# Global maxima of the next batch issued beside the local attention of the present one, in a fused two-layer block kernel

## The chip, the cores and the metric

The kernel runs on one core of one Trainium2 chip, as one program and one launch. The metric is device time in microseconds, of which a profiled execution gives the span of the core's work. TensorE (matmuls, and transposes as matmuls) writes to PSUM, whose eight banks hold 128 partitions x 512 fp32 each; VectorE (DVE), ScalarE (ACT), GpSimd (POOL) and SyncE (SP, which issues most DMAs) have an in-order queue each and meet through semaphores.

## The reference

x has 8 batches of 512 tokens of 128 features; two layers follow one another, each an attention and a feed-forward part with adaptive normalisation. Layer 0 has a recurrent attention (its state is scanned over time) and eight experts, of which two are taken for each token. Layer 1, which the change touches, computes this:

```
x = x + pos_emb                                   # 16 heads of 8 features
local: softmax(w w^T * scale) w                   # windows of 64 tokens
comp  = conv(x, stride 4) -> 64 tokens;  gt = [comp, global_memory]   # 128 tokens
glob: softmax(x gt^T * scale) gt                  # all 512 tokens against 128
mix = sigmoid([local, glob] @ gate_w + gate_b)
out = (mix * local + (1 - mix) * glob) @ out_w + out_b
x   = x + ga * out ;  h = layernorm(x) * (1 + cb) + sb
gout = h @ Wgate ; top 2 of 8 experts by token    # then the experts of layer 1
```

## The kernel before

The stages follow one another: the recurrent stage of layer 0 (`recurrent_rows`), its experts, the attention of layer 1 (`attention_rows`), its experts, and the last sum. Only the two attention stages are touched. All operands are fp32.

**Order.** In each attention stage every engine runs its own `step(i, ...)`, where i counts batches. A step works on batch i (`units`), finishes batch i-1 (`prev`: mixing, projection, residual, second normalisation, routing) and prepares batch i+1 (`nxt`: input, transposes, convolution). The orders are written out by hand for each engine; the semaphores count events over all batches. The first and the last step or steps are written out, the middle ones are in a loop (`eng.Fori`) of two steps a turn.

**One batch in layer 1.** The 16 heads are four groups (`NHG`) of four; a group's features are 32 partitions. TensorE's matmuls on one group use 32 of its rows, so four groups can be in the array together. (1) `score_global`: 16 matmuls (4 token tiles x 4 groups) into a ring of six banks (`RING`); `max_global` on VectorE takes the maximum of each bank (`maxg`). (2) `max_T` turns the maxima, `less_max_global` (ScalarE, L1395) negates them. (3) For each of the four heads r of a group: `again_global` computes the products again, keys on partitions, in banks 0 to 3, and adds the negative maximum with a second matmul; `exps` on ScalarE; `attend_global` accumulates values in bank 6 and sums in bank 7. Between these stand `score_local` and `max_local` (8 units, banks 4 and 5). (4) `max_T` on the local maxima, `less_max_local`, `again_local` twice with `exps`, `attend_local` twice (64 instructions of 17 columns each, banks 4, 5 and then 6, 7), `norm_local`, `turn_out` (bank 0), `mixed_T`. (5) In the next step `gate`, `gate_tanh`, `difference` (GpSimd), `mix`, `project` (bank 6), `residual`, normalisation (GpSimd), `modulate`, transposes of h2 (bank 4), `logits` (bank 1), `router` and `place` (VectorE), `rank` (TensorE), `scatter` (GpSimd, eight indirect DMAs).

**Where the maxima stand.** VectorE's step begins with the second `norm_local` of batch i-1 and all sixteen `max_global` of batch i. TensorE's step begins with the first scores of batch i, `turn_out` of batch i-1, `local_values`, `global_values`, `gate` and the rest of the scores; then it waits for all sixteen maxima before `max_T`. So the scores and maxima of a batch stand after the local part of the batch before, which ends its step with `attend_local`, `turn_out` and `rank`.

## Time and profile before

| | us |
|---|---|
| median of 3 runs | 1670.3 (1667.21 to 1675.65) |
| the profiled execution, its own time | 1672.45 |
| its span | 1670.6 |
| TensorE busy (matmul) | 1293.1 (77%) |
| VectorE busy | 878.5 (53%) |
| GpSimd busy | 594.8 (36%) |
| ScalarE busy | 492.3 (29%) |
| granted TensorE clock, mean over the span | 0.826 |

The table says which engine has most to do over the whole span, not what a stage waits for. The recurrent stage runs to about 530 us, layer 0's experts to about 700, the attention of layer 1 from there to about 1345, and its experts to 1640. The granted clock is a share of full speed: 1.00 is 2.4 GHz, 0.50 is 1.2 GHz, and a value between is a stretch that holds both.

### The profile page before, as it was taken

The numbers are of one execution on the slowest core, as the hardware profiler recorded it, in microseconds if no ns is written. First come the engines' busy times: TensorE is split into PE (matmuls) and PEld (weight loads), VectorE is DVE, ScalarE is ACT, GpSimd is POOL, SyncE is SP. The second block draws the span as 40 slices with busy tenths as digits, with TensorE's granted clock in tenths as the row PEclk, the third lists the DMA queues.
The fourth block names the chain that finished last, engine by engine and source line by source line (L and its number), as shares of the span: only waits on it lengthen the run. The fifth ranks groups of instructions, "written<-read, shape, count | busy, mean of one in ns | idle before, by whom it ended". The sixth has DMA issues, their size and how long they took to land. (4 is left out here: it accounts for less than half of the span.)

```text
span 1670.6 us, 25845 instructions
## 1 busy us (share of the span) xinstructions
PE 1293.1 (77%) x7540; PEld 767.3 (46%) x7541; DVE 878.5 (53%) x2161; ACT 492.3 (29%) x1080; POOL 594.8 (36%) x628
## 2 busy tenths in 40 slices
PE   2767786777764599769889889888988269999991
PEld 1334444444443256436466454636645135555551
DVE  3466787788664222244545445454443336566565
ACT  0222222222221255413313132231322024443441
POOL 1345565555444245522323324323331302222221
PEclk9899898888875699968868677777866579999996
DMA  6001101101111432211101010110000051111105
GB/s 244 19 0 37 49 20 53 34 27 45 32 42 35 171 106 76 70 35 41 47 14 47 15 47 20 55 45 16 27 14 28 25 164 39 32 32 38 32 21 162
DMA packets 93985, 85.73 MB, mean 51 GB/s; under 512 B 10265, under 2 KB 85402, under 8 KB 92970
## 3 DMA queue, kind: packets, MB, share of 16 engines
q1 hardware_dynamic: 84922, 65.93, 12.8%
q0 software_dynamic: 8704, 17.97, 3.3%
q8 instruction: 54, 0.88, 0.2%
q10 hardware_dynamic: 256, 0.53, 0.1%
q14 instruction: 49, 0.40, 0.1%
HBM read 55.93 MB, written 30.07 MB: 51 GB/s over the span
## 5 line engine op out<-in xcount | busy, mean ns | idle before, releaser
L1050 POOL DMA_INDIRECT slots<-pay,slot x128 | 129.7, 1013 | 225.5 <-DVE slot L562 175.5
L1556 PE MATMUL bank<-consts,region 128*128 128x128 f32 x512 | 84.9, 317 | 103.5 <-POOL region L1087 103.4
L1666 PE MATMUL bank<-wgl,rows 128*128 x288 | 138.4, 603 | 12.4 <-ACT rows L1278 11.9
L1065 POOL DMA_INDIRECT y<-region,xin x80 | 76.6, 957 | 199.1 <-ACT region L1295 178.5
L1556 PEld LDWEIGHTS bank<-consts,region 128*128 128x128 f32 x512 | 75.1, 222 | 148.2 <-POOL region L1087 133.5
L1087 POOL TENSOR_TENSOR region<-region 128x512 f32<-128x512 f32 x64 | 83.1, 1299 | 147.8 <-DVE region L767 132.7
L1278 ACT ACTIVATE rows<-bank 128x256 f32<-128x256 f32 x216 | 80.9, 382 | 100.9 <-PE bank L1660 99.8
L1065 POOL DMA_INDIRECT y<-hh,region x64 | 61.4, 959 | 123.7 <-ACT hh L1295 109.0
L1411 ACT ACTIVATE w0uv<-bank 128x512 f32<-128x512 f32 x128 | 66.1, 602 | 124.4 <-PE bank L1825 124.4
L627 DVE TENSOR_TENSOR rows<-bank,w0uv 128x512 f32<-128x512 f32 x72 | 49.7, 691 | 97.9 <-PE bank L1666 88.9
L1861 PE MATMUL bank<-values_l,w0uv 64*128 64x17 f32 x1024 | 91.4, 328 | 3.4 <-ACT gtT L1380 3.4
L1861 PEld LDWEIGHTS bank<-values_l,w0uv 64*128 64x128 f32 x1024 | 89.8, 272 | 5.7 <-issue 5.0
L901 DVE TENSOR_REDUCE rows<-bank 128x4 f32<-128x512 f32 x128 | 79.5, 683 | 23.1 <-PE bank L1792 22.7
L908 DVE TENSOR_REDUCE maxl<-bank 128x8 f32<-128x512 f32 x64 | 41.2, 686 | 95.7 <-PE bank L1803 95.1
L1660 PEld LDWEIGHTS bank<-consts,rows 128*128 128x128 f32 x432 | 57.6, 142 | 73.6 <-issue 50.4
L619 DVE TENSOR_TENSOR rows<-region,bank 128x256 f32<-128x256 f32 x72 | 30.3, 421 | 114.8 <-ACT region L1283 107.3
L1660 PE MATMUL bank<-consts,rows 128*128 128x128 f32 x432 | 80.5, 275 | 5.7 <-DVE rows L630 5.7
L1214 ACT ACTIVATE region<-bank 128x512 f32<-128x512 f32 x64 | 38.3, 598 | 155.2 <-PE bank L1548 155.2
L1652 PE MATMUL bank<-w0uv,rows 128*128 x144 | 78.1, 629 | 2.9 <-issue 1.8
L1666 PEld LDWEIGHTS bank<-wgl,rows 128*128 128x128 f32 x288 | 49.6, 192 | 51.6 <-issue 51.6
L1652 PE MATMUL bank<-w,rows 128*128 x144 | 66.6, 606 | 0.8 <-ACT rows L1274 0.8
L613 DVE TENSOR_TENSOR rows<-bank,b 128x512 f32<-128x512 f32 x72 | 49.7, 690 | 17.2 <-PE bank L1652 17.2
(308 smaller groups left out, 2673.0 us busy)
## 6 DMA issues: line engine op xcount, KB each, us to landing
xin<-slots SPq DMA_DIRECT2D x80, 65.0 KB
region<-slots SPq DMA_DIRECT2D x64, 65.0 KB, 1.9
mrow<-mods SPq DMA_DIRECT2D x16, 256.0 KB, 4.4
xres<-x SPq DMA_DIRECT2D x16, 256.0 KB, 2.3
wgl<-in_wgl SPq DMA_DIRECT2D x1, 4096.0 KB, 13.9
rows<-y SPq DMA_DIRECT2D x8, 512.0 KB, 4.0
wgl<-y SPq DMA_DIRECT2D x8, 512.0 KB, 7.5
wgl<-in_x SPq DMA_DIRECT2D x8, 256.0 KB, 3.0
```

Source lines behind the costliest of these rows:

```text
L613: V.tensor_tensor(bS[:, k, :], bank[k][:, :], b12[:, bass.ds(ex_of[h][k], 1), :].squeeze(1), ALU.add).then_inc(m("s"), 1)
L901: V.tensor_reduce(maxg[:, t, g * QD:g * QD + HG], bank[RING[n % 6]].rearrange("p (h k) -> p h k", h=HG), axis=AX, op=ALU.max).then_inc(S[" ...
L1050: p.indirect_dma_start(io["slots"], bass.IndirectOffsetOnAxis(ap=slot[:, k, t:t + 1], axis=0), pay[:, k, t, :], None).then_inc(S["scattere ...
L1065: p.indirect_dma_start(io["y"], bass.IndirectOffsetOnAxis(ap=xins[par][:, h, k, P + 1:P + 2].bitcast(U32), axis=0), bYs[par][:, h, k, :], ...
L1087: G_.tensor_tensor(pr[:, j % 2, :], st[:, j % 2, :], rS[:, j % 2, :], ALU.mult).then_inc(S["a_pr"], 1)
L1278: A.activation(bT[:, k, :], bank[5 + k % 2][:, 0:2 * P], ACT.Copy).then_inc(m(s_out), 1)
L1411: A.activation(expT[k % 2][:, g, :], bank[g], ACT.Exp, scale=SCALE).then_inc(S["c_exp"], 1)
L1556: ins = M(bank[7][:, tile(t)], pr[:, j % 2, tile(t)], center, start=(j == 0 and t == 0), stop=(j == DH - 1 and t == NT - 1), skip_group_ch ...
L1652: M(bank[k][:, :], bxT[:, h % 2, tile(k)], w, start=True, stop=True).then_inc(m("up"), 1)
L1660: ins = nc.tensor.transpose(bank[5 + k % 2][:, tile(c)], src[:, k, tile(c)], ident)
L1666: ins = M(bank[k][:, :], bT[:, k, tile(c)], wgl[:, bass.ds(ex_of[h][k], 1), c, :].squeeze(1), start=c == 0, stop=c == FC - 1)
L1861: ins = M(bank[4 + 2 * l + w][:, o:o + 2 * DH + 1], expT_l[l][w * WIN:(w + 1) * WIN, t, h, :, :].rearrange("p k q -> p (k q)"), values_l[w ...
```

## The change

It does the following.

1. `max_global` and `score_global` of batch i+1 move into step i, among `again_local` and `attend_local` of batch i. Those of batch 0 stand ahead of step 0. The step then begins with `max_T`.
2. The ring of six banks becomes banks 4 and 5 in an order written out (`BANK_G`, `BANK_L`); `attend_local` writes banks 6, 7 and then 0, 1 (`VALUES_BANK`), is cut in two halves by t, and `turn_out`, `project`, `front_T`, the transposed global values and the logits change banks.
3. `turn_out` of the second half, `local_values`, `global_values`, `rank`, `gate`, `front_T` and `compress` now stand in the first half of TensorE's step. The router's second half, `place`, `rank` and `scatter` of batch b stand a step later (`prev2`), and the stage has one more step.
4. Both attention stages lose their loops: all steps are written out.

```diff
-        RING = (2, 3, 4, 5, 0, 1)
+        BANK_G = (4, 5, 4, 5, 4, 5, 4, 5, 5, 4, 5, 4, 4, 5, 4, 5)
+        BANK_L = (4, 5, 4, 5, 4, 5, 5, 4)
+        VALUES_BANK = (6, 0)
...
-            front(0, 0)
-            step(0, 0, True, False, True)
-            with eng.Fori(0, NB // 2 - 1) as g:
-                step(g * 2 + 1, 1, True, True, True)
-                step(g * 2 + 2, 0, True, True, True)
-            step(NB - 1, 1, True, True, False)
-            step(NB, 0, False, True, False)
+            front()
+            for i in range(NB + 2):
+                step(i, i % 2, i < NB, 1 <= i <= NB, i + 1 < NB, i >= 2)
...
-            step(2, 0, True, True, True, True)
-            with eng.Fori(1, NB // 2 - 1) as g:
-                step(g * 2 + 1, 1, True, True, True, True)
-                step(g * 2 + 2, 0, True, True, True, True)
+            for b in range(2, NB - 1):
+                step(b, b % 2, True, True, True, True)
```

VectorE's step of layer 1:

```diff
+                if nxt:
+                    add_front(i + 1, q)
+                    stats_front(i + 1, q)
+                if units:
+                    max_local(i, 0)
+                    max_local(i, 1)
+                if prev2:
+                    router(1, i - 2, 0.0, 1)
+                    place(1, i - 2)
+                if units:
+                    max_local(i, 2)
+                    max_local(i, 3)
                 if prev:
                     mix(b, q)
                 if units:
+                    max_local(i, 4)
+                    max_local(i, 5)
+                if nxt:
+                    positions(i + 1, q)
+                if units:
+                    max_local(i, 6)
                 if prev:
                     residual(b, q)
                 if units:
+                    max_local(i, 7)
+                if nxt:
+                    global_keys(i + 1, q)
+                if units:
+                    norm_global(i, p)
+                if nxt:
+                    for n in range(8):
+                        max_global(i + 1, n)
+                if prev:
+                    modulate(b, q)
+                if nxt:
+                    max_global(i + 1, 8)
+                    max_global(i + 1, 9)
                 if units:
                     norm_local(i, 0, not prev)
+                if nxt:
+                    for n in range(10, SG):
+                        max_global(i + 1, n)
+                if units:
+                    norm_local(i, 1, False)
                 if prev:
                     router(1, b, 0.0, 0)
```

TensorE's step, with the waits that a score has now:

```diff
+                    if b:
+                        t_.wait_ge(S["c_neg"], (b - 1) * NEG_STEPS + NEG_STEPS)
+                elif n == 1:
+                    t_.wait_ge(S["c_comp"], b + 1)
+                elif n == 9 and prev:
+                    t_.wait_ge(S["c_h2T"], b - 1)
+                elif n == 13 and b:
+                    t_.wait_ge(S["c_nev"], (b - 1) * 4 + 2)
+                else:
+                    last = max(w for w in range(n) if BANK_G[w] == BANK_G[n])
+                    t_.wait_ge(S["c_mx"], b * UNITS + last + 1)
...
                 if units:
+                    t_.wait_ge(S["c_mx"], i * UNITS + SG)
+                    max_T(i, maxg, bank[7], SG)
+                    again_global(i, p, 0, False)
                 if prev:
                     turn_out(b, 1)
                 if units:
+                    if prev2:
+                        t_.wait_ge(S["r1"], (i - 2) * R_STEPS[1] + 1)
+                    local_values(i, p)
                     global_values(i)
+                    t_.wait_ge(S["c_neg"], i * NEG_STEPS + 1)
+                    again_global(i, p, 0, True)
+                    score_local(i, p, 0, nxt)
+                    score_local(i, p, 1, nxt)
+                if prev2:
+                    rank(1, i - 2)
+                if prev:
+                    gate(b, q)
+                if units:
+                    again_global(i, p, 1, False)
+                    again_global(i, p, 1, True)
+                    score_local(i, p, 2, nxt)
+                    score_local(i, p, 3, nxt)
+                    if prev:
+                        t_.wait_ge(S["c_tm"], b + 1)
+                    if prev2:
+                        t_.wait_ge(S["q_f"], (i - 2 + NB) * Q_STEPS + Q_STEPS)
+                    attend_global(i, 0)
+                    again_global(i, p, 2, False)
+                    again_global(i, p, 2, True)
+                    score_local(i, p, 4, nxt)
+                    score_local(i, p, 5, nxt)
+                if nxt:
+                    t_.wait_ge(S["c_mx"], i * UNITS + SG + 5)
+                    front_T(i + 1)
+                if units:
+                    attend_global(i, 1)
+                    again_global(i, p, 3, False)
+                    again_global(i, p, 3, True)
+                    score_local(i, p, 6, nxt)
+                    score_local(i, p, 7, nxt)
                 if prev:
                     if units:
+                        t_.wait_ge(S["c_mx"], i * UNITS + SG + 7)
                     t_.wait_ge(S["c_owg"], 2 * b + 2)
                     t_.wait_ge(S["c_oT"], b + 1)
+                    project(bank[5], oT, 1).then_inc(S["c_proj"], 1)
+                if units:
+                    attend_global(i, 2)
+                    max_T(i, maxl, bank[4], UNITS)
+                if nxt:
                     if prev:
                         t_.wait_ge(S["c_x"], b + 1)
+                    compress(i + 1, q)
+                if units:
+                    attend_global(i, 3)
+                    again_local(i, p, 0)
+                if nxt:
+                    score_global(i + 1, q, 0, prev)
+                    score_global(i + 1, q, 1, prev)
+                if units:
+                    again_local(i, p, 1)
+                if nxt:
+                    score_global(i + 1, q, 2, prev)
+                    score_global(i + 1, q, 3, prev)
+                if units:
+                    t_.wait_ge(S["c_ng"], i + 1)
+                    attend_local(i, 0, 0)
+                if nxt:
+                    score_global(i + 1, q, 4, prev)
+                    score_global(i + 1, q, 5, prev)
+                if units:
+                    attend_local(i, 0, 1)
+                if nxt:
+                    score_global(i + 1, q, 6, prev)
+                    score_global(i + 1, q, 7, prev)
                 if prev:
+                    if nxt:
+                        t_.wait_ge(S["c_mx"], (i + 1) * UNITS + 7)
+                    elif units:
                         t_.wait_ge(S["c_neg"], i * NEG_STEPS + NEG_STEPS)
                     t_.wait_ge(S["c_h2"], 2 * b + 2)
                     transposes(bank[4], h2).then_inc(S["c_h2p"], 1)
+                if nxt:
+                    score_global(i + 1, q, 8, prev)
+                if units:
+                    attend_local(i, 1, 0)
+                if nxt:
+                    score_global(i + 1, q, 9, prev)
+                    score_global(i + 1, q, 10, prev)
+                if units:
+                    attend_local(i, 1, 1)
+                if nxt:
+                    score_global(i + 1, q, 11, prev)
+                    t_.wait_ge(S["c_mx"], (i + 1) * UNITS + 11)
+                if units:
+                    turn_out(i, 0)
+                if nxt:
+                    score_global(i + 1, q, 12, prev)
...
+                if nxt:
+                    score_global(i + 1, q, 13, prev)
+                    score_global(i + 1, q, 14, prev)
+                    score_global(i + 1, q, 15, prev)
```

ScalarE's and GpSimd's steps follow: ScalarE negates the maxima first, then copies the values, then `mixed_T`, the first exponentials, `gate_tanh` and the router's exponential; GpSimd does `norm_front`, `gated_out`, `difference`, then the scatter of batch i-2, and only then the second normalisation of batch i-1.

## Rows read from the trace of the kernel before

**Rows 1.** Busy time by engine in one steady step of the attention stage

```profile
core 0: us, PE busy (x) PEld busy (x) DVE busy (x) ACT busy (x) POOL busy (x), PEclk, DMA share, GB/s
944.00:1016.00 72.00, 65.16 (x561) 38.29 (x560) 35.82 (x95) 20.67 (x42) 24.41 (x27) 0.74 0.12 35
```

**Rows 2.** Timeline of ScalarE, the negated maxima: start us, us, instruction [idle before]

```profile
739.63 0.60 ACT L1395 ACTIVATE rows<-bank 128x512 f32<-128x512 f32 x1 [9.49 <-PE bank L1811]
...
799.42 0.60 ACT L1395 ACTIVATE rows<-bank 128x512 f32<-128x512 f32 x1 [6.68 <-PE bank L1811]
...
872.09 0.60 ACT L1395 ACTIVATE rows<-bank 128x512 f32<-128x512 f32 x1 [6.68 <-PE bank L1811]
...
1231.12 0.60 ACT L1395 ACTIVATE rows<-bank 128x512 f32<-128x512 f32 x1 [6.75 <-PE bank L1811]
```

**Rows 3.** Timeline of TensorE, one round of the global part, and front_T

```profile
886.51 1.14 PE L1821 MATMUL bank<-hT,rows 32*128 32x512 f32 x8
...
887.48 1.03 PE L1825 MATMUL bank<-rows,pick_g 32*128 32x512 f32 x8
...
888.44 1.11 PE L1803 MATMUL bank<-region,hT 32*64 32x256 f32 x16
...
889.48 1.07 PE L1849 MATMUL bank<-w0uv,values_g 128*32 128x512 f32 x8
...
890.36 1.04 PE L1851 MATMUL bank<-w0uv,ones_g 128*32 128x512 f32 x8
...
898.59 0.66 PE L1476 MATMUL bank<-consts,w0d 128*128 128x128 f32 x4
```

**Rows 4.** Timeline of TensorE, local values, logits and turned output

```profile
982.44 4.37 PE L1861 MATMUL bank<-values_l,w0uv 64*128 64x17 f32 x64 [0.51 <-ACT gtT L1380]
...
986.74 1.88 PE L1488 MATMUL bank<-gatec,rows 128*128 128x8 f32 x8
...
988.55 7.01 PE L1861 MATMUL bank<-values_l,w0uv 64*128 64x17 f32 x64
...
995.50 1.97 PE L1872 MATMUL bank<-consts,hh 128*64 128x128 f32 x8
```

**Rows 5.** TensorE in stretches of 2 us: busy (instructions), granted clock, DMA share, GB/s

```profile
986.00:988.00 2.00, 2.00 (x14) 0.50 0.00 0
...
1012.00:1014.00 2.00, 0.36 (x1) 0.67 0.07 23
```

**Rows 6.** Timeline, gate, the last eight maxima and the turned maxima

```profile
1006.70 1.13 PE L1878 MATMUL bank<-w0d,gwT 128*128 128x512 f32 x2
...
1009.90 4.98 DVE L901 TENSOR_REDUCE rows<-bank 128x4 f32<-128x512 f32 x8 [0.51 <-PE bank L1792]
...
1014.94 1.11 PE L1811 MATMUL bank<-consts,rows 128*128 128x128 f32 x4 [2.58 <-DVE rows L901]
```

**Rows 7.** Timeline, first scores and maxima of batch 0

```profile
726.14 2.09 PE L1792 MATMUL bank<-rows,hT 32*128 32x512 f32 x8 [1.13 <-DVE rows L895]
...
728.38 9.98 DVE L901 TENSOR_REDUCE rows<-bank 128x4 f32<-128x512 f32 x16 [2.29 <-PE bank L1792]
```

**Rows 8.** Timeline, first of projection, residual, first product of modulate

```profile
876.94 0.49 PE L1481 MATMUL bank<-owg,w0d 128*128 128x128 f32 x2
...
880.89 0.69 DVE L946 TENSOR_TENSOR x<-x,bank 128x512 f32<-128x512 f32 x1 [2.53 <-PE bank L1483]
...
895.62 0.68 DVE L953 TENSOR_TENSOR pay<-xh,mrow 128x512 f32<-128x512 f32 x1
```

**Rows 9.** Timeline of VectorE after place, with and without a jump back

```profile
928.83 0.36 DVE L926 RECIPROCAL recl<-bank 128x32 f32<-128x32 f32 x1 [3.23 <-issue]
...
1000.85 0.36 DVE L926 RECIPROCAL recl<-bank 128x32 f32<-128x32 f32 x1 [0.27 <-DVE slot L562]
```

**Rows 10.** Timeline of ScalarE, recurrent stage, first copy of two neighbouring steps

```profile
262.83 0.60 ACT L1218 ACTIVATE wgl<-bank 128x512 f32<-128x512 f32 x1 [6.38 <-PE bank L1556]
...
320.99 0.60 ACT L1218 ACTIVATE wgl<-bank 128x512 f32<-128x512 f32 x1 [6.38 <-PE bank L1556]
```

**Rows 11.** Timeline of TensorE, logits of the last batch

```profile
1318.56 1.87 PE L1488 MATMUL bank<-gatec,rows 128*128 128x8 f32 x8 [0.69 <-ACT rows L1453]
```

More of the change, by code:

```diff
@@ L945, in residual @@
                 v.wait_ge(S["c_proj"], b + 1)
-                V.tensor_tensor(Xf, Xf, bank[6], ALU.add).then_inc(S["c_x"], 1)
+                V.tensor_tensor(Xf, Xf, bank[5], ALU.add).then_inc(S["c_x"], 1)
                 v.wait_ge(S["c_x"], b + 1)
@@ L1010, in _ @@
             v.wait_ge(S["prep_v"], MASKS)
-            attention_rows(v, front, step)
+            front()
+            for n in range(SG):
+                max_global(0, n)
+            attention_rows(v, lambda: None, step)
             tables(1)
@@ L1764, in compress, with local_values @@
                 ins.then_inc(S["c_conv"], 1)
-            def local_values(b, p, first):
-                if not first:
-                    t_.wait_ge(S["c_nl"], b * 4)
+            def local_values(b, p):
                 for t in range(NT):
@@ L1798, in score_local @@
                     t_.wait_ge(S["c_xm"], b * HG + HG)
-                t_.wait_ge(S["c_mx"], b * UNITS + SG - 1 + m)
+                    t_.wait_ge(S["c_va"], b * VA_STEPS + VA_STEPS)
+                elif m == 1:
+                    if b:
+                        t_.wait_ge(S["c_nev"], b * 4)
+                elif m == 7 and nxt:
+                    t_.wait_ge(S["c_hT"], b + 2)
+                else:
+                    last = max(w for w in range(m) if BANK_L[w] == BANK_L[m])
+                    t_.wait_ge(S["c_mx"], b * UNITS + SG + last + 1)
                 for t in range(2):
@@ L1879, in gate, with front, step @@
                 M(bank[6], gwT[:, 1, :], lgT[q][:, 0, :], start=False, stop=True).then_inc(S["c_gate"], 1)
-            def front(b, p):
-                front_T(b)
-                compress(b, p)
-            def step(i, p, units, prev, nxt):
+            def front():
+                front_T(0)
+                compress(0, 0)
+                for n in range(SG):
+                    score_global(0, 0, n, False)
+            def step(i, p, units, prev, nxt, prev2):
                 b, q = i - 1, 1 - p
                 if units:
-                    for n in range(4):
-                        score_global(i, p, n, not prev)
+                    t_.wait_ge(S["c_mx"], i * UNITS + SG)
+                    max_T(i, maxg, bank[7], SG)
+                    again_global(i, p, 0, False)
                 if prev:
@@ L1900, in step @@
-                    gate(b, q)
-                if units:
-                    for n in range(8, SG):
-                        score_global(i, p, n, not prev)
-                    t_.wait_ge(S["c_va"], i * VA_STEPS + VA_STEPS)
-                    max_T(i, maxg, bank[7], SG)
-                    again_global(i, p, 0)
-                    score_local(i, p, 0)
-                    score_local(i, p, 1)
-                if prev:
+                        t_.wait_ge(S["c_mx"], i * UNITS + SG + 7)
                     t_.wait_ge(S["c_owg"], 2 * b + 2)
```

239 lines of the change are left out of this document (88 added, 151 removed).

## The prediction, made before the changed kernel was run

> **What bounds the kernel now.** I read the busy time by stage first. In the steady part of the layer 1 attention TensorE is busy 65 of 72 us, VectorE 36, ScalarE 21 and GpSimd 24, and TensorE's mean granted clock is only 0.74 [rows 1]. So the stage hangs on TensorE's in-order queue and on that clock. Then I read one operation that occurs once a batch, the negated maxima (L1395): its starts give the length of a step. Batch 0 to 1 takes 59.8 us, 1 to 2 takes 72.7, and 1 to 7 takes 431.7, so 71.95 a step [rows 2]. In the global part TensorE runs without a gap at full clock: one round of four heads is 0.97 (products again) + 0.96 (bias) + 1.04 (two local scores) + 0.88 + 0.97 (values, sums) = 4.82 us [rows 3]. After it come the local values, 4.30 us for the first half at full clock and 6.95 for the second at half clock (0.50), with the router's logits between them [rows 4, 5]. Last comes the serial piece that the change is aimed at: sixteen maxima at 0.62 us each on VectorE, with TensorE mostly waiting and then 2.58 us idle before it may turn the maxima [rows 6].
>
> **The change part by part.** A step is walked from the end of maximum 15 (0) to the end of the next maximum 15. The durations are rows; the sums are my estimates from them.
>
> *TensorE's work.* Removed: nothing. Added: nothing. But score_global is issued otherwise. Before, the matmuls of four row groups followed one another and a quad cost about 0.97 us, as the quads of [rows 3] do. Now two banks alternate, so they go in ten small groups (0-1, 2-3, 4-5, 6-7, 8, 9-10, 11, 12, 13-14, 15), each between matmuls that use the same rows of the array. What does such a group cost? At least half a quad a pair (sum 3.9 us, no growth), at most as much as a quad. I take 0.93, because two local scores of two row groups already last 1.04 [rows 3], no less than a quad. So 9.3 for 3.9, and a step's matmuls grow from about 49.3 to 54.6 us at full clock. At half clock eight score instructions last 2.09 [rows 7], so a group costs some 1.75.
>
> *First half of a step, to the last attend_global.* The present order needs about 27.7 us: from 870.9, which is 1.2 before the negation at 872.09 [rows 2], to front_T's start at 898.6 [rows 3]. To it are added turn_out (1.1 at full clock, 1.97 at half [rows 4]), local_values and global_values (0.9 to 1.5), rank (0.6 to 1.0), gate (1.92 [rows 6]), front_T and compress (1.8): 6.3 to 8.2 us. All of it but the last 1.8 and most of turn_out lay beside the maxima, for nothing. New waits: attend_global(0) waits for place of batch i-2. Behind it stands all of TensorE's queue. VectorE has by then norm_local 1.3, router 2.5, add_front and statistics 3.6, two maxima 1.3, then a wait for ScalarE's exponential behind gate_tanh behind gate, the weights 1.2 and place 2.8, and is through at 16.1, while TensorE is ready at 14.0: 2.1 idle. project now waits for local maximum 6, and max_T for maximum 7, which stands on VectorE behind residual: project 3.3, residual with its statistics 2.0, maximum 0.65 [rows 8], of which attend_global(2) hides 1.9; 1.1 idle in all. Result: attend_global(3) ends at 36.7 instead of 27.7 + 1. One or two short low stretches of the clock may add 1.
>
> *Second half.* again_local 0 and 1 with the exponentials between them and two score groups: 6.8 (8.7 before, with front_T's and compress' share gone). First local values with two groups: 5.1. Then groups 6-7, and a new wait: h2's transposes stand behind maxima 6 and 7 and modulate's two products, 2 x 0.65 + 2 x 0.69 [rows 8] = 2.7 idle, with the rest of TensorE's queue behind them. Then 1.1 for h2, 1.7, 3.5, 1.8, 3.5, 1.7 (score groups and the halves of the second local values at half clock), turn_out 2.0, group 12 1.7, logits 1.8, the last groups and maxima with their round trips 4.9. Together 6.8 + 5.1 + 1.8 + 2.7 + 23.7 = 40.1; the half clock begins some 5 us into the local values, as now. Step: 36.7 + 1 + 40.1 = 77.8, I take 78 (74 to 82). The maxima's 10 us are indeed gone from VectorE's chain: it has 36 us of work in 78. They come back as ten groups on TensorE (9.3 to 17 us) and as 6 to 8 us of work that had lain beside them.
>
> *Clock.* In the present kernel it falls when the local values (17 columns) have run for 3 us: 0.50 at 986 [rows 5]; it also falls under maxima paced by VectorE (0.67 at 1012, after scores of one row group at a time) [rows 5]. The new second half alternates just these two kinds. So I put it at half clock from there to the dense work of the next step, some 35 us a step, as much as now.
>
> *Written-out loops.* At each jump back of the attention loop VectorE's next operation comes 3.23 us late with no releaser, against 0.27 in the step without a jump [rows 9]. Two jumps: -6.4 us, already in the sum, since 71.95 includes them and 78 doesn't. The recurrent stage has one jump, between its steps 4 and 5; its squares come 58.16 us apart there [rows 10], as in the next step: 0. The Trainium skill ("Runtime: NRT & Kernel Launch", Instruction fetch mechanics) says a taken branch out of the fetched window forces a fetch before execution goes on, and that straight code is fetched ahead. By that rule alone all three jumps would cost and 9.7 would be saved; the recurrent rows show one that doesn't. More code for all engines I cost at 0 (bounds 0 to +5; the written-out steps of the present kernel show no stalls).
>
> *Bank changes, the other queues.* Routing's bank 6, mixed_T from bank 5 and compress' wait for c_x change no duration. GpSimd's scatter moves a step later and off the way of difference; its queue has 24 us of work [rows 1]. SP's loads wait for the same events. 0, covered by the step's length.
>
> *Ends.* Front: batch 0's maxima stand alone with two banks. Before, 9.98 us for 16 [rows 7], after 2.2 for the first scores. Now a bank's turn is a score (1.9 at half clock, 1.0 at full) plus 0.8 for maximum and signals; eight turns of 2.7, and more where 7-8 and 11-12 share a bank: about 23 us at half clock, 16 at full, against 12.3. +10.7 (+4 to +12). Step 0 lacks the work of a batch before: 63 against 59.8. Step 1 lacks place: 75.5. Tail: step 7 has no next scores, but its longer first half, then gate, projection, and one GpSimd norm behind eight scatters; I get logits of the last batch over 90.5 us after the last maximum, and the present kernel has them over at 1320.4, 90.5 after 1229.9, the end of maximum 15 before the negation at 1231.12 [rows 2, 11]. 0 (-8 to +8).
>
> **Sum.** 63 + 75.5 + 5 x 78 = 528.5 against 491.5 [rows 2]: +37. Front +10.7. Against the profiled execution's 1672.45: 1720. The median of before lies 2.15 lower than that execution, so 1718.
>
> **The rivals.** *A, the clock stays high.* If the denser mix of scores and local values keeps the full clock, the walk gives 34.7 + 30 = 65 for a step, 66 with a little loss; 52 + 63 + 5 x 66 = 445, -46.5, front +6: about 1630. For it: TensorE is nowhere idle for long any more, and the clock was full in the whole dense global part. Against it: the clock fell at 1012 and at 986 though TensorE counted as busy [rows 5]. The Trainium skill ("TensorE: Matmul & The Clock Gate", Part 1) says low clock is the default and sustained activity lifts it; by that rule filling TensorE's idle time speaks for this rival. It decides when less than some 15 of the 35 slow microseconds remain.
> *B, small groups are cheap.* If a pair costs half a quad, TensorE's path loses 5 us a step at full clock and 8 at half, with half of it taken again by waits for maxima: steps of 72 to 74, total 1675 to 1690. Or the two rivals in part: a step of 71 gives 480, with the front's +10.7 the time of now. For it: tiles of different rows do run together. Against it: the neighbours use the same rows.
> *C, more waits.* On both ping-pong banks a late VectorE holds TensorE, which has everything behind it. A further 4 us a step gives 1745.
> *D, it does not overlap at all* is the same as C with 8 us: 1770; nothing in the orders enforces it.
>
> **How the numbers follow.** Chances: my forecast (steps of 75 to 81, 1695 to 1740) 0.45; B and mixtures 0.22 (half of them between 1662 and 1679); A 0.25; C and D 0.08. The forecast is mine because the sum of TensorE's work and the order of its queue are plain, the clock is not. Likeliest case's own range 1695 to 1740; 1635 to 1742 leaves out about 2 in 10. Slower by over 0.5% (the least that a measurement of this kernel can tell from none): 0.62; within: 0.10; faster: 0.28.
>
> **What would show it.** The starts of the negated maxima: 78 us apart (66 would be A, 72 B). Granted clock in steady steps 0.75 (A: over 0.9). TensorE busy about 70 of 78. TensorE idle 2 us before the first attend_global and 2.7 before h2's transposes. Front's maxima over 20 us. Wrong it would be if ten score groups cost under 6 us a step together, if the clock holds through the local values, or if first half and second half overlap where I let TensorE wait.

## The result, and the profile after

The changed kernel takes 1773.2 us (median of 10 runs, 1766.2 to 1777.3) against 1671.0 us of the kernel before: a ratio of 1.0616, 95% interval 1.0594 to 1.0639. It is slower, as forecast, but by some 102 us and not by 48. The profiled execution has a span of 1772.2 us against 1670.6, so 101.6 us are to be found.

The page of the changed kernel, a line each of its parts 1 (busy us, share of the span, instructions) and 4 (the chain that ended last, share of the span by engine):

```profile
PE 1388.8 (78%) x7540; PEld 782.7 (44%) x7541; DVE 892.8 (50%) x2161; ACT 491.3 (28%) x1080; POOL 601.2 (34%) x628
...
PE 49%; DVE 4%; issue 4%; POOL 1%; DMA 1%; SPq 1%; ACT 1%; POOLq 0%; ACTq 0%; DVEq 0%
```

TensorE has 96 us more to be busy with (1388.8 for 1293.1), with the same 7540 matmuls. In the chain of the kernel before, TensorE's share was 15%, because the chain followed back no further than the last stage; here it runs back through the attention stage, and TensorE has 49 of its some 61%.

The negated maxima (L1406, before L1395), which mark the steps as in [rows 2]:

```profile
749.28 0.60 ACT L1406 ACTIVATE rows<-bank 128x512 f32<-128x512 f32 x1 [26.62 <-PE bank L1832]
...
815.28 0.60 ACT L1406 ACTIVATE rows<-bank 128x512 f32<-128x512 f32 x1 [6.97 <-PE bank L1832]
...
894.57 0.60 ACT L1406 ACTIVATE rows<-bank 128x512 f32<-128x512 f32 x1 [9.84 <-PE bank L1832]
...
983.10 0.60 ACT L1406 ACTIVATE rows<-bank 128x512 f32<-128x512 f32 x1 [9.85 <-PE bank L1832]
...
1068.49 0.60 ACT L1406 ACTIVATE rows<-bank 128x512 f32<-128x512 f32 x1 [9.85 <-PE bank L1832]
...
1324.61 0.60 ACT L1406 ACTIVATE rows<-bank 128x512 f32<-128x512 f32 x1 [9.85 <-PE bank L1832]
```

So the steps last 66.0, 79.3, 88.5 and then four times 85.4 us: 575.3 from the first to the last, against 491.5 [rows 2]. The whole difference falls into five pieces:

| piece | before | after | difference |
|---|---|---|---|
| start to the compressed keys of batch 0 | 725.1 | 722.3 | -2.7 |
| from there to the first negation (scores and maxima of batch 0) | 14.6 | 26.9 | +12.4 |
| seven steps | 491.5 | 575.3 | +83.8 |
| last negation to the first transpose of layer 1's experts | 114.1 | 121.0 | +7.0 |
| experts and end | 325.4 | 326.6 | +1.2 |

One steady step by engine, the answer to [rows 1]:

```profile
core 0: us, PE busy (x) PEld busy (x) DVE busy (x) ACT busy (x) POOL busy (x), PEclk, DMA share, GB/s
1068.00:1154.00 86.00, 76.81 (x564) 40.16 (x565) 38.36 (x96) 20.77 (x43) 25.23 (x27) 0.72 0.10 29
```

86 us with a mean granted clock of 0.72, against 72 us with 0.74. Since the clock has two levels, 1.2 and 2.4 GHz, that is (1 - 0.72) x 2 x 86 = 48 us of half clock a step against (1 - 0.74) x 2 x 72 = 37. VectorE, ScalarE and GpSimd do much what they did (38, 21 and 25 us for 36, 21 and 24); TensorE is busy 77 us for 65.

The first half of that step, timeline (start us, us, instruction, idle before it). L1832 are the turned maxima, L1872 is attend_global, L1491 and L1496 are matmuls that follow a local maximum, L1866 the first matmuls of the second half:

```profile
1067.37 1.09 PE L1832 MATMUL bank<-consts,rows 128*128 128x128 f32 x4 [0.88 <-DVE rows L894]
...
1084.62 1.93 PE L1872 MATMUL bank<-w0uv,values_g 128*32 128x512 f32 x8 [3.17 <-issue]
...
1091.67 0.66 PE L1491 MATMUL bank<-consts,w0d 128*128 128x128 f32 x4 [0.79 <-DVE maxl L901]
...
1097.94 0.49 PE L1496 MATMUL bank<-owg,w0d 128*128 128x128 f32 x2 [0.79 <-DVE maxl L901]
...
1106.27 1.07 PE L1872 MATMUL bank<-w0uv,values_g 128*32 128x512 f32 x8
...
1108.12 1.12 PE L1866 MATMUL bank<-region,hT 32*64 32x256 f32 x32
```

From the turned maxima to the last attend_global's end it is 40.8 us (1067.4 to 1108.1); the same stretch was 27.7 and 30.7 in two steps of the kernel before. The longest idle time, 3.17 us, is that for place; behind two of the local maxima (VectorE, L901) TensorE stands 0.79 us each.

The second half, the same columns. L1805 are global scores of the next batch (x4 is a pair of scores, x2 a single one), L1884 local values, L1491 the transposes of h2:

```profile
1114.48 1.13 PE L1805 MATMUL bank<-rows,wsh 32*128 32x512 f32 x4
...
1115.54 1.96 PE L1884 MATMUL bank<-values_l,w0uv 64*128 64x17 f32 x32
...
1118.76 3.60 PE L1884 MATMUL bank<-values_l,w0uv 64*128 64x17 f32 x32
...
1122.29 2.08 PE L1805 MATMUL bank<-rows,wsh 32*128 32x512 f32 x4
...
1127.15 1.09 PE L1491 MATMUL bank<-consts,pay 128*128 128x128 f32 x4 [2.79 <-DVE pay L948]
...
1128.17 2.07 PE L1805 MATMUL bank<-rows,wsh 32*128 32x512 f32 x2
...
1130.17 3.60 PE L1884 MATMUL bank<-values_l,w0uv 64*128 64x17 f32 x32
...
1133.70 2.07 PE L1805 MATMUL bank<-rows,wsh 32*128 32x512 f32 x4
...
1135.71 3.60 PE L1884 MATMUL bank<-values_l,w0uv 64*128 64x17 f32 x32
```

This is what carries the case. A pair of scores holds TensorE for 1.06 us at full clock (1114.48 to 1115.54) and for 2.01 at half (1133.70 to 1135.71), and a single score at half clock holds it for 2.00 too (1128.17 to 1130.17). From 1118.8 on all is at half clock, and but for the wait for h2 and two waits of under 0.9 us at the end TensorE goes from one to the next: the half of the local values takes 1.89 at full clock and 3.53 at half. The four groups after them, not shown, last 2.07 or 2.08 as well. Four scores of four row groups in a row took 2.09 at half clock in the kernel before [rows 7], no more than a single one here. The ten groups hold TensorE for some 17.4 us together; in a step of the kernel before the same sixteen scores held it for some 7 (x8 are four scores):

```profile
998.38 2.09 PE L1792 MATMUL bank<-rows,hT 32*128 32x512 f32 x8
...
1005.42 1.35 PE L1792 MATMUL bank<-rows,hT 32*128 32x512 f32 x8
...
1008.62 3.75 PE L1792 MATMUL bank<-rows,hT 32*128 32x512 f32 x16
```

The 10 us of maxima on VectorE are hidden indeed, but TensorE's queue has hardly a hole left to hide the scores in.

### The profile page after: what moved, and what is told of

The parts are those of the page before. It is cut to its first block, busy times and chain, and to the rows that moved or that the text cites. A ratio compares the mean times of both kernels' runs of the same rounds, so it can differ in the third digit from the quotient of the medians.

```text
span 1772.2 us, 23834 instructions
## 1 busy us (share of the span) xinstructions
PE 1388.8 (78%) x7540; PEld 782.7 (44%) x7541; DVE 892.8 (50%) x2161; ACT 491.3 (28%) x1080; POOL 601.2 (34%) x628
## 4 chain that ended last, share of the span: by engine, by line
PE 49%; DVE 4%; issue 4%; POOL 1%; DMA 1%; SPq 1%; ACT 1%; POOLq 0%; ACTq 0%; DVEq 0%
PE bank L1805 8%; PE bank L1681 7%; PE bank L1884 6%; PE bank L1667 3%; PE bank L1847 3%; PE bank L1872 2%; PE bank L1691 2%; PE bank L1874 2%; PE bank L1824 2%; PE bank L1839 2%; PE bank L1866 2%; PE bank L1895 2%; PE bank L1675 2%; DVE rows L894 1%; PE bank L1860 1%
## 5 line engine op out<-in xcount | busy, mean ns | idle before, releaser
L894 DVE TENSOR_REDUCE rows<-bank 128x4 f32<-128x512 f32 x128 | 84.5, 687 | 199.0 <-PE bank L1805 198.8
L1058 POOL DMA_INDIRECT slots<-pay,slot x128 | 137.5, 1074 | 120.4 <-issue 96.2
L1038 POOL TENSOR_SCALAR vepsf<-mvf 128x4 f32<-128x4 f32 x16 | 9.7, 607 | 371.3 <-DVE mvf L481 361.3
L1095 POOL TENSOR_TENSOR region<-region 128x512 f32<-128x512 f32 x64 | 83.8, 1310 | 140.2 <-DVE region L760 110.8
L1884 PEld LDWEIGHTS bank<-values_l,w0uv 64*128 64x128 f32 x1024 | 99.4, 295 | 34.4 <-issue 34.4
L1884 PE MATMUL bank<-values_l,w0uv 64*128 64x17 f32 x1024 | 102.6, 347 | 0.0
L901 DVE TENSOR_REDUCE maxl<-bank 128x8 f32<-128x512 f32 x64 | 41.9, 687 | 83.1 <-PE bank L1824 82.7
L1805 PE MATMUL bank<-rows,hT 32*128 32x512 f32 x128 | 74.1, 1010 | 7.7 <-DVE rows L894 6.6
L1805 PE MATMUL bank<-rows,wsh 32*128 32x512 f32 x128 | 72.0, 962 | 3.7 <-DVE rows L894 3.7
```

Source lines behind the costliest of these rows:

```text
L894: V.tensor_reduce(maxg[:, t, g * QD:g * QD + HG], bank[BANK_G[n]].rearrange("p (h k) -> p h k", h=HG), axis=AX, op=ALU.max).then_inc(S["c_ ...
L1058: p.indirect_dma_start(io["slots"], bass.IndirectOffsetOnAxis(ap=slot[:, k, t:t + 1], axis=0), pay[:, k, t, :], None).then_inc(S["scattere ...
L1095: G_.tensor_tensor(pr[:, j % 2, :], st[:, j % 2, :], rS[:, j % 2, :], ALU.mult).then_inc(S["a_pr"], 1)
L1805: M(bank[BANK_G[n]], xTs[p][heads(g), tile(t)], gmk[p][heads(g), :, :], start=True, stop=True).then_inc(S[f"c_S{n % 2}"], 1)
L1884: ins = M(bank[VALUES_BANK[l] + w][:, o:o + 2 * DH + 1], expT_l[l][w * WIN:(w + 1) * WIN, t, h, :, :].rearrange("p k q -> p (k q)"), value ...
```

## The experiments

Each is compared with the kernel before, in runs of the same chip: the ratio. "From the changed kernel", and other differences between two experiments, are differences of the medians. Not all ran on one chip: the kernel before took 1674.8 us beside the short scores, the early exponential, the matmuls of no use in the changed kernel and the written-out loops, 1667.9 beside four others and 1675.3 beside the last. The ratios give the same differences to within 3 us, but for the last experiment, where it is said.

**The scores' own streaming.**

```diff
-                M(bank[BANK_G[n]], xTs[p][heads(g), tile(t)], gmk[p][heads(g), :, :], start=True, stop=True)
+                M(bank[BANK_G[n]][:, 0:P], xTs[p][heads(g), tile(t)], gmk[p][heads(g), 0, :], start=True, stop=True)
```

> The changed kernel with the sixteen global scores cut to 128 of their 512 columns (the maxima are then those of other numbers; order, waits and all else stay). Theory (each group of one or two scores stands in TensorE's queue for as long as it streams, 0.95 us at full clock and 2.0 at half): three groups lose 0.65 and seven lose 1.4, so about -12 us a step, and -8 in the front; about 1680. Rival (the new waits and VectorE's turn set the pace, not the streaming): under 3 us a step, over 1750.

1688.6 us, ratio 1.0092 (1.0064 to 1.0120): 85 us from the changed kernel, where three quarters of the score columns were left out and nothing else. Its negated maxima:

```profile
736.98 0.60 ACT L1406 ACTIVATE rows<-bank 128x512 f32<-128x512 f32 x1 [16.38 <-PE bank L1832]
...
863.89 0.60 ACT L1406 ACTIVATE rows<-bank 128x512 f32<-128x512 f32 x1 [6.01 <-PE bank L1832]
...
1239.96 0.60 ACT L1406 ACTIVATE rows<-bank 128x512 f32<-128x512 f32 x1 [6.00 <-PE bank L1832]
```

The five steps between the last two rows take 75.2 us in the mean (73.1 to 76.8), for 86.0 in the changed kernel (894.57 to 1324.61): 10.8 us less. The first negation comes 12.3 us earlier. I had expected 12 and 8. A group now holds TensorE for 0.42 us at full clock and 0.72 at half, for 1.06 and 2.00, which over the ten groups is some 11 us. So the time in which a small group of scores streams is on TensorE's path almost in full. The rival, waits and VectorE's turn alone, is out. The run doesn't tell what the cutting into groups costs by itself: it takes away three quarters of what the scores would cost as quads, too.

**The bank deal alone, in the old order.** A ring of two banks in the kernel before:

```diff
-        RING = (2, 3, 4, 5, 0, 1)
+        RING = (2, 3)
...
-                if n >= 6:
-                    t_.wait_ge(S["c_mx"], b * UNITS + n - 5)
+                if n >= 2:
+                    t_.wait_ge(S["c_mx"], b * UNITS + n - 1)
```

> The kernel before, in its old order, with a ring of two banks (2 and 3) for the global scores in place of six. Theory (with two banks a maximum waits for its own score's round trip, and scores of one or two row groups at a time leave the clock low): each batch's maxima go from 10 us to 15 at full clock and 21 at half, so +6 to +11 us a step, total 1720 to 1760. Rival (two banks suffice, since the maximum of 0.62 us hides the next score): 0 to +10 us in total, and the bank deal is no part of the loss.

1764.5 us, ratio 1.0548 (1.0486 to 1.0611): +97 us with no overlap and no cut of the local part. (The waits of the first scores change with the ring, and the one for the scatter goes behind the last score; not shown in the diff.) More than the 50 to 90 that I gave it: the seven steps last 589.2 us for 491.5, so 14 more each where I had 6 to 11. Some scores (L1785) and maxima (L901) of one batch in it, and the turned maxima (L1804) after them:

```profile
1049.99 2.08 PE L1785 MATMUL bank<-rows,hT 32*128 32x512 f32 x4
...
1053.76 1.29 DVE L901 TENSOR_REDUCE rows<-bank 128x4 f32<-128x512 f32 x2
...
1056.61 1.29 DVE L901 TENSOR_REDUCE rows<-bank 128x4 f32<-128x512 f32 x2 [1.56 <-PE bank L1785]
...
1079.68 1.11 PE L1804 MATMUL bank<-consts,rows 128*128 128x128 f32 x4 [0.78 <-DVE rows L901]
```

A pair of maxima starts 2.85 us after the last pair (1053.76 to 1056.61), where six banks let them follow at 0.62 [rows 6]. The piece from the first score to the turned maxima lasts 29.7 us (1049.99 to 1079.68), for 16.6 before (998.4 to 1014.9). Its mean clock tells why two banks are dearer here than a count of round trips at full clock (columns as in the steady step above; the clock is third from the end):

```profile
1049.00:1080.00 31.00, 26.23 (x56) 10.78 (x56) 13.92 (x30) 3.02 (x8) 9.89 (x11) 0.56 0.06 18
```

Two banks let one or two scores stream at a time; the clock is at half for most of the piece (0.56), and at half clock each round trip is longer again.

**The wait for place.** On ScalarE the router's exponential goes ahead:

```diff
                     mixed_T(b, q, 1)
+                if prev2:
+                    a.wait_ge(S["r_sorted"], i - 2 + NB + 1)
+                    A.activation(ex[:, :, :], ex[:, :, :], ACT.Exp).then_inc(S["r_exp"], 1)
                 if units:
                     exps(i, 0, not prev)
                 if prev:
                     gate_tanh(b)
-                if prev2:
-                    a.wait_ge(S["r_sorted"], i - 2 + NB + 1)
-                    A.activation(ex[:, :, :], ex[:, :, :], ACT.Exp).then_inc(S["r_exp"], 1)
```

> The changed kernel with the router's exponential on ScalarE moved ahead of the first exponentials and of gate_tanh, so that the weights and place on VectorE, and the first attend_global behind them, need not wait for gate. Theory (the wait for place is on TensorE's path, 3.2 us of idle in a steady step): 2.5 to 3.5 us a step in six steps, and 1 to 2 us more each where the clock then no longer falls: -15 to -30 us. Rival (the idle time only moves to the next wait, that for the local maxima): 0 to -5 us.

1743.8 us, ratio 1.0430 (1.0384 to 1.0477): 29 us from the changed kernel, at the long end of the theory, but not by its sum. The last four steps are 3.0 to 3.4 us shorter and the one of 88.5 us 6.2, all seven together 18.9; another 13.2 come from the end of the stage (last negation to the experts' first transpose: 107.8 us for 121.0), which the theory did not name. The first attend_global of a step now waits 1.04 us for 3.17:

```profile
1155.39 1.06 PE L1872 MATMUL bank<-w0uv,values_g 128*32 128x512 f32 x8 [1.04 <-issue]
```

**The wait for h2**, on top of that edit. On VectorE modulate goes ahead of four maxima:

```diff
                 if nxt:
-                    for n in range(8):
+                    for n in range(4):
                         max_global(i + 1, n)
                 if prev:
                     modulate(b, q)
+                if nxt:
+                    for n in range(4, 8):
+                        max_global(i + 1, n)
```

> The changed kernel with the router's exponential early, as in that experiment, and with modulate on VectorE after global maximum 3 instead of 7. Theory (TensorE waits 2.8 to 3.5 us for h2's transposes behind two maxima and modulate, with all its queue behind): another -2 to -3 us a step, total 1720 to 1730. Rival (the maxima that are now later hold the next scores as long as modulate held h2): 0 to -5 us in total, 1739 to 1744.

1731.6 us, ratio 1.0361 (1.0300 to 1.0421): 12 us from the run with the early exponential, 42 from the changed kernel. That is between theory and rival, and nearer the theory: the steps are 1.6 us shorter, for 2 to 3 expected. TensorE's wait for h2 falls from 2.79 to 0.78 us:

```profile
1185.52 1.11 PE L1494 MATMUL bank<-consts,pay 128*128 128x128 f32 x4 [0.78 <-DVE rows L894]
...
1186.56 2.07 PE L1808 MATMUL bank<-rows,hT 32*128 32x512 f32 x2
...
1188.56 3.60 PE L1887 MATMUL bank<-values_l,w0uv 64*128 64x17 f32 x32
```

With both waits cut, still 60 us stay against the kernel before, and the scores hold TensorE for the same 2.00 us (1186.56 to 1188.56).

**The clock.** Matmuls of no use in the changed kernel:

```diff
+            def fill(out, p, n, cols=512):
+                for _ in range(n):
+                    M(out[:, 512 - cols:512], ident, xTs[p][:, 0:cols], start=True, stop=True, skip_group_check=True)
...
                 for h in range(H // 2):
+                    if h % 4 == 2:
+                        fill(bank[VALUES_BANK[l]], b % 2, 1, 240)
...
+                    fill(bank[6], p, 3)
                     if prev2:
                         t_.wait_ge(S["q_f"], (i - 2 + NB) * Q_STEPS + Q_STEPS)
...
                         t_.wait_ge(S["c_mx"], (i + 1) * UNITS + 7)
+                        fill(bank[4], p, 3)
```

> The changed kernel with matmuls of no use added on TensorE where it waits and among the local values: three of 512 columns ahead of the wait for place, three ahead of the wait for h2, and one of 240 columns for every eight matmuls' pairs of the local values (eight a step). At full clock they take some 5 us in all where TensorE waits anyway and 3 us among the local values. Theory (over half of the second half's length is the half clock): clock over 0.9 in the stage, steps of 68 to 74 us instead of 85.4, total 1660 to 1700. Rival (length comes from waits and order, the clock matters little): steps of 88 or more, total over 1790.

1831.8 us, ratio 1.0951 (1.0895 to 1.1006): +58 us. From the second on the steps last 90.6 to 93.7 us, which is the rival's number, but the run doesn't settle the question, since the clock did not stay high (mean 0.76 for 0.70 between 850 and 1250 us). TensorE's busy time and granted clock, in four stretches:

```profile
core 0: us, PE busy (x), PEclk, DMA share, GB/s
1146.00:1148.00 2.00, 2.00 (x25) 1.00 0.04 8
1150.00:1152.00 2.00, 2.00 (x10) 0.50 0.00 0
1166.00:1168.00 2.00, 2.00 (x14) 1.00 0.90 267
1172.00:1174.00 2.00, 2.00 (x9) 0.50 0.00 0
```

It fell at the local values in spite of the short matmuls among them, rose once after the dense ones ahead of h2, and fell again at the next local values. The two sets of three did not fare alike:

```profile
1116.07 1.06 PE L1872 MATMUL bank<-w0uv,values_g 128*32 128x512 f32 x8 [0.45 <-DVE slot L555]
...
1160.21 5.47 PE L1879 MATMUL bank<-hT,consts 128*128 128x512 f32 x6 [0.78 <-DVE rows L894]
```

Behind the first set attend_global ran at full clock (1.06 us for 1.93) and waited 0.45 us for 3.17. The second ran at half clock and took 5.3 us of the queue where TensorE had waited 2.8 for h2, so it lengthened what it was to fill. So the price that the half clock has in the changed kernel's second half was not measured by a run that keeps it away. What it does to single pieces stands in the rows above: 1.06 against 2.01, 1.89 against 3.53.

**The loops.** In the kernel before:

```diff
-            with eng.Fori(0, NB // 2 - 1) as g:
-                step(g * 2 + 1, 1, True, True, True)
-                step(g * 2 + 2, 0, True, True, True)
+            for b in range(1, NB - 1):
+                step(b, b % 2, True, True, True)
...
-            step(2, 0, True, True, True, True)
-            with eng.Fori(1, NB // 2 - 1) as g:
-                step(g * 2 + 1, 1, True, True, True, True)
-                step(g * 2 + 2, 0, True, True, True, True)
+            for b in range(2, NB - 1):
+                step(b, b % 2, True, True, True, True)
```

> The kernel before with nothing changed but the loops of both attention stages written out. Theory: two jumps back of the layer 1 stage cost 3.2 us each and the recurrent one nothing, so -6.4 us, about 1665. Rival 1 (longer code is fetched late and stalls the engines): 0 to +10 us. Rival 2 (each jump costs, the recurrent one too): -9.7 us.

1659.3 us, ratio 0.9921 (0.9892 to 0.9950), which is faster than the kernel before, by some 13 us (8 to 18). That is more than the 6.4 of the theory; the 9.7 of rival 2 lie within the noise. Its span is 9.6 us shorter (1661.0 against 1670.6). The negated maxima on both sides of where the jumps were:

```profile
872.81 0.60 ACT L1392 ACTIVATE rows<-bank 128x512 f32<-128x512 f32 x1 [6.75 <-PE bank L1808]
...
941.39 0.60 ACT L1392 ACTIVATE rows<-bank 128x512 f32<-128x512 f32 x1 [6.75 <-PE bank L1808]
...
1009.77 0.60 ACT L1392 ACTIVATE rows<-bank 128x512 f32<-128x512 f32 x1 [6.75 <-PE bank L1808]
...
1081.41 0.60 ACT L1392 ACTIVATE rows<-bank 128x512 f32<-128x512 f32 x1 [6.74 <-PE bank L1808]
```

The steps with a jump behind them (872.81 to 941.39 and 1009.77 to 1081.41) go from 72.2 to 68.6 and from 75.1 to 71.6 us, 3.5 us each. In this run VectorE's operation behind place starts without the 3.23 us of [rows 9]. But the step between them, which had no jump, goes from 71.9 to 68.4 as well, and the last two by -3.0 and +3.0: with and without jumps, steps differ by some 3 us, for the clock's sake, as the account below shows. So 7.0 of the 9.6 fit the two jumps, and the steps' lengths alone don't show it. The first negation comes 0.2 us earlier (739.4 for 739.6), so the recurrent stage has no share to speak of.

**Can the old order be had cheaper?** Three more versions of the kernel before, all with written-out loops. First, three matmuls of no use ahead of the turned maxima:

```diff
                     t_.wait_ge(S["c_va"], i * VA_STEPS + VA_STEPS)
+                    fill(bank[7], p, 3)
                     max_T(i, maxg, bank[7], SG)
```

> The kernel before with written-out loops and three matmuls of no use (512 columns, bank 7) after the last global score, where TensorE waits 2.6 us for the last maxima. Theory (the half clock at the start of a step comes from that wait and costs some 3 us a step): clock full at the turned maxima, steps 2.5 to 3.5 us shorter than with written-out loops alone, total about 1635 to 1642. Rival (at half clock they outlast the wait, or the clock falls at the next thin stretch anyway): 0 to +5 us against written-out loops alone, 1659 to 1665.

1643.6 us, ratio 0.9822 (0.9759 to 0.9885); 15 us below the written-out loops. The theory had said 17 to 24, the rival 0. Its last six steps take 67.7 us in the mean for 70.1, so 2.4 less where the theory had 2.5 to 3.5. The turned maxima (L1808) now run at full clock, 0.63 us for 1.11 [rows 6]:

```profile
1073.72 0.63 PE L1808 MATMUL bank<-consts,rows 128*128 128x128 f32 x4
```

The stretch around their start, and below it the one of the kernel before in which its turned maxima start (us, TensorE's busy time, clock):

```profile
1072.00:1074.00 2.00, 2.00 (x8) 1.00 0.00 0
```

```profile
1014.00:1016.00 2.00, 1.06 (x7) 0.50 0.00 0
```

Before, the clock stood at 0.67 in the wait ahead of it [rows 5] and at 0.50 here. With the matmuls of no use it still falls to 0.50 twice later in the step.

Second, on VectorE the second norm_local ahead of place:

```diff
                 if prev:
                     router(1, b, 0.0, 0)
                     router(1, b, 0.0, 1)
+                if units:
+                    norm_local(i, 1, False)
+                if prev:
                     place(1, b)
```

> The kernel before with written-out loops and, on VectorE, the second norm_local of a batch ahead of place of the batch before it. Theory: place (2.4 us) leaves the way of the turned output and of the first maxima; 1.0 to 1.3 us a step, total 1649 to 1653. Rival (place then stands ahead of the maxima all the same): 0, 1659.

1645.2 us, ratio 0.9838 (0.9782 to 0.9894): 14 us below the written-out loops, for 6 to 10 expected. Its last six steps take 67.5 us in the mean for 70.1, so 2.6 less for 1.0 to 1.3; where the rest comes from was not taken apart. TensorE's wait for the last maxima stays what it was (2.67 us).

Third, all of it together:

> The kernel before with written-out loops, the second norm_local ahead of place, and the three matmuls of no use ahead of the turned maxima: the three edits of earlier runs together. Theory (they shorten different pieces of a step: -9.6, some -13 and some -12 us in all): 1632 to 1638. Rival (earlier maxima leave the matmuls of no use less idle time to hide in, so the two share a gain): 1641 to 1646.

1645.6 us, ratio 0.9818 (0.9792 to 0.9844), no faster than either edit alone (0.9822 and 0.9838); its last six steps take 67.9 us in the mean. The median is the rival's number. By ratio it would be 1640 beside a kernel before of 1670.3, between rival and theory, so the two ranges are not told apart; but the three measured gains added up would give some 1627. The rival's reason is not what the trace shows: the matmuls of no use take the same 2.7 us, the turned maxima behind them start at once and at full clock (1133.54, 0.62 us), and with norm_local alone the idle time ahead of the turned maxima was still 2.67 us. What is new is a wait ahead of the projection (L1479):

```profile
1137.30 0.69 DVE L934 SCALAR_TENSOR_TENSOR rows<-rows 128x512 f32<-128x512 f32 x1 [3.85 <-POOL rows L1141]
...
1138.87 0.46 PE L1479 MATMUL bank<-owg,w0d 128*128 128x128 f32 x2 [1.74 <-DVE w0d L937]
```

TensorE waits 0.9 to 1.8 us in each of these steps for mix on VectorE (L934, L937), and that for GpSimd's difference (L1141). With either edit alone TensorE has no wait there. So part of the gain goes to the next wait; no run takes that one away.

## Why the prediction was right or wrong, point by point

**Right: the direction and its mechanism.** TensorE's in-order queue bounds the stage, and scores that used to hide beside the maxima came onto it in ten small groups. The short scores show that the scores' streaming is on the path (85 us), and the rows show the order of work as it was walked: the waits for place (3.17 us, forecast 2.1), for local maxima (1.6 in two, forecast 1.1) and for h2 (2.79, forecast 2.7) are where they were put.

**Wrong: the size, +102 for +48.** The step that failed is the sum of a step, 78 us for 85.4, and with it the upper end of 82: +37 forecast for the seven steps, +83.8 measured. Its terms, mis-sized one by one:

- *First half to the last attend_global: 37.7 with its allowance, measured 40.8.* I set out from 27.7 us of one step where the next had 30.7, that is from the luckier of two clocks. The wait for place ended at 17.3 us after the turned maxima's start and not at 16.1, and since TensorE stood still before it, the products after it ran at half clock (L1872 took 1.93 us for 1.07; behind a wait of 1.04 us, with the early exponential, it took 1.06). I had allowed 1 us in all for such falls. The sum was also short by its own parts: 27.7 + 6.3 to 8.2 + 2.1 + 1.1 is 37.2 to 39.1 before the allowance, and not 36.7.
- *Second half: 40.1, measured 44.6.* A group at half clock costs 2.00 and not 1.75, and seven or eight of the ten are at half clock: 2 us. A single score costs as much as a pair or a quad. The half clock began at 1118.8, after the first half of the local values' first part, some 2 us sooner than I had put it. Half clock in a step: 48 us, and I had said 35, "as much as now".
- *First steps: 66.0 and 79.3, forecast 63 and 75.5, and 88.5 for the third, forecast 78;* not taken apart.
- *Front: +12.4, forecast +10.7.* Turns of 2.85 us, and two of 3.45 where two scores in a row share a bank; I had 2.7.
- *Tail: +7.0, forecast 0 (-8 to +8).* Step 7 has the long first half too, and there is nothing at its end to pay it back. The early exponential took 13 us off this piece.
- *Ahead of the stage: -2.7, forecast 0.*

Most of the terms come from one fault: I walked the new order at the durations of the good case and gave the clock one value for a half step, although two steps of the kernel before already differed by 3 us for the clock's sake alone (the same eight matmuls of attend_global took 1.07 us at 884.66 and 1.94 at 958.25).

**Right in kind: the loops.** 7.0 us at the two jumps where 6.4 were forecast, in a run that is some 13 us faster in all; the recurrent jump costs nothing that shows, as its rows had said [rows 10]. The Trainium skill ("Runtime: NRT & Kernel Launch", Instruction fetch mechanics) ties the cost to a taken branch that leaves the fetched window. The attention loop agrees with it (3.23 us of VectorE's time with no releaser [rows 9], gone when the loop is written out); the recurrent loop has a jump behind which no such time shows.

**The bank deal was the cheapest-looking part and the dearest.** In the step I had costed it only as ten small groups (9.3 us for 3.9 at full clock), and in the front at 10.7 us. In the old order two banks alone cost 97 us, nearly as much as the whole change. Two banks in the old order and two banks in the new one come out 9 us apart (1764.5 and 1773.2). The old order still had its loops there, and writing them out was worth some 13 us, so by an estimate from these two runs (no run has both) the new order is some 20 us slower on equal terms: the overlap earns back less than its own waits and small groups cost. With two of those waits cut the new order is 33 us better than the run with two banks, and by the same estimate some 20 better on equal terms. No run overlaps the stages with more than two banks for the scores.

**The rivals.** A, a clock that stays high, is out for this mix of work: it fell at the local values even with matmuls of 240 columns among them. Against A I had counted TensorE as busy at 1012 too, and misread the row: it was busy for 0.36 of 2 us there [rows 5]; only the fall at 986 came with TensorE counted busy. B, cheap small groups, is out: a single score costs 2.00 us. C, more waits on two banks, held in kind: two waits together were worth 42 us. C with 8 us a step more, which is also D's time (1770), is nearest to what came, with 0.08 for the two together. D's own mechanism, no overlap, did not happen: the scores and maxima of the next batch stand among the local values, and VectorE's part is off the path.

## What to carry to other kernels

Before work is moved beside other work, ask what ran beside it in its old place, and whether the moved piece loses its neighbours: four scores on four row groups in a row cost what one costs alone, and cut into pairs and singles among other shapes the sixteen scores held TensorE for 17.4 us where they had held it for some 7. Count PSUM banks as part of the schedule; a ring cut from six to two turned a queue at VectorE's pace (0.62 us) into round trips (1.4 us each). And take TensorE's durations from the slow case where the new order has thin stretches, for a wait behind which the clock falls is paid again in what follows it (1.93 us for 1.07 behind the wait for place).

## What the runs showed of the hardware that was not expected

An idle stretch can be worth filling: three useless matmuls in a wait of TensorE made the kernel 15 us faster, by 0.9% of its time, and the work after the wait ran at full clock. It doesn't hold for every wait: in the changed kernel the ones ahead of h2 ran at half clock and took 5.3 us in a wait of 2.8. In the Trainium skill ("TensorE: Matmul & The Clock Gate", Part 1) the low clock is the default that activity lifts; the trace agrees here (1.00 for 0.67 and 0.50 around the turned maxima). It also shows stretches among the local values in which TensorE counts as busy for 2.00 of 2 us and the clock is 0.50 (986 in [rows 5]).

In the changed kernel one operation of VectorE on 4 elements a partition (L525) took 1.58 us beside 0.17 for its like, and ended with GpSimd's multiplication of 512 columns (L1151):

```profile
1079.59 0.17 DVE L523 SCALAR_TENSOR_TENSOR rsm<-rsm,ex 128x4 f32<-128x4 f32 x1
...
1079.79 1.58 DVE L525 TENSOR_SCALAR rsm<-rsm 128x4 f32<-128x4 f32 x1
...
1080.08 1.25 POOL L1151 TENSOR_TENSOR rows<-w0d 128x512 f32<-128x512 f32 x1
```

The Trainium skill ("SBUF — State Buffer", Who interferes with whom) has VectorE and GpSimd share a port pair as an exclusive lock. The rows fit that, 1.4 us late in the chain to place in each of the steady steps looked at (from 994.40, 1079.79 and 1165.16); no run was made to take GpSimd's operation away, so the lock is not shown. In the run with early exponential and early modulate, GpSimd's multiplication comes after it (1063.31), and the same operation takes 0.17 us at 1060.07 and at most 0.32 in the whole run. The delay is in the wait for place that the early exponential shortened.
